# One root and one reciprocal for two tiles of h, a first x tile loaded alone, and new orders on all engines

## The diff under test

Tiles 0 and 1, and tiles 2 and 3, share one root (GpSimd) and one reciprocal (VectorE) of h's scales; tiles 4 to 7 keep their own. The first x tile is loaded alone on SyncE's queue, the second by ScalarE's. Steps change engines:

| step | before | after |
|---|---|---|
| centring of x | POOL 0, 4, 6, 7; ACT 1, 2, 5; DVE 3 | POOL 0, 6; ACT 1, 2, 4, 7; DVE 3, 5 |
| halving of x, of ctx (first half) | ACT; DVE | DVE; ACT |
| rounding of the up weights | ACT | POOL |
| moves of transposed weights, 0 and 5 of six | DVE | ACT |
| centring of x1 | POOL 0, 1, 6; ACT 2, 4, 5, 7 | POOL 1, 5; ACT 0, 2, 4, 6, 7 |
| rounding of x1, by batch | ACT 0, 1, 2; POOL 3 | ACT 0, 1, 3; DVE 2 |
| weighting of h | POOL 0, 1, 2, 4 to 7; DVE 3 | POOL 0, 1, 2, 4, 5, 7; DVE 3, 6 |
| rounding of h | ACT 0, 1, 4, 5, 6; POOL 2; DVE 3, 7 | ACT 1, 3, 5, 6; POOL 0, 2, 4; DVE 7 |
| moves of x1's transposed tiles (q2T) | ACT 0, 1, 3; DVE 2 | ACT 0, 1, 2; DVE 3 |
| moves of h's transposed tiles (q3T) | ACT 0, 1, 2, 4, 5, 6; DVE 3, 7 | ACT 0, 1, 2, 3, 5, 6; DVE 4, 7 |

All five lists get a new order. Cut to its core, with GpSimd's list in full:

```diff
+        PAIRED = (0, 1)
+
+        def tiles3(t):
+            return slice(t - t % J, t - t % J + J) if t // J in PAIRED else slice(t, t + 1)
+
+        def rooted(t):
+            return t + 1 - sum(b in PAIRED for b in range(t // J + 1)) + (t // J in PAIRED and t % J == 0)
+
         def scaled3(t):
-            return S3 * (t + 1) + (t in SPLIT)
+            paired = sum(b in PAIRED for b in range(t // J))
+            return S3 * tiles3(t).stop - paired - (t // J in PAIRED) + (t in SPLIT)

...
+            def load_x_tile(j):
+                sp.dma_start(x_sb[:, j, :], x_v[:, 0, j]).then_inc(d_x[0], 16)
+
...
-            load_x(0)
+            load_x_tile(0)
...
             def root_3(t):
-                pool.wait_ge(s_sumsq, t + 1)
-                pool.tensor_tensor(m3[:, t, 1:2], sumsq[:, t:t + 1], half[:, t:t + 1], ALU.pow).then_inc(s_rms, 1)
+                ts = tiles3(t)
+                pool.wait_ge(s_sumsq, ts.stop)
+                pool.tensor_tensor(m3[:, ts, 1], sumsq[:, ts], half[:, ts], ALU.pow).then_inc(s_rms, 1)
...
             x_gains(0)
-            centre_x(4)
+            ctx_gain(0)
             scale_ctx(0)
-            ctx_gain(0)
+            centre_x(6)
             attn_gain(0)
+            root_1(1)
+            scale_ctx(1)
+            weight_unit(GATE)
+            round_weights(UP)
+            x_gains(1)
+            scale_x(1)
             attn_gain(1)
-            centre_x(6)
-            centre_x(7)
-            root_1(1)
-            weight_unit(GATE)
-            scale_ctx(1)
-            scale_x(1)
-            centre_x1(0)
+            centre_x1(1)
             ctx_gain(1)
             weight_unit(UP)
-            centre_x1(1)
+            attn_gain(2)
             root_2(0)
             weight_unit(DOWN)
-            x_gains(1)
-            attn_gain(2)
+            attn_gain(3)
             round_weights(DOWN)
+            root_2(1)
             row_scales(0)
-            root_2(1)
-            attn_gain(3)
             ternary(DOWN)
             row_scales(1)
             add_x(6)
+            centre_x1(5)
             root_2(2)
             add_x(7)
             weigh_h(0)
-            root_3(0)
+            weigh_h(1)
             row_scales(2)
-            centre_x1(6)
-            weigh_h(1)
+            root_3(1)
             root_2(3)
-            root_3(1)
             weigh_h(2)
-            root_3(2)
+            quant_3(0)
             down_gains(0)
-            quant_2(3)
+            root_3(3)
             row_scales(3)
             weigh_h(4)
-            root_3(3)
+            quant_3(2)
+            weigh_h(5)
             down_gains(1)
             root_3(4)
-            weigh_h(5)
             down_gains(2)
             root_3(5)
-            quant_3(2)
             down_gains(3)
-            weigh_h(6)
+            quant_3(4)
             root_3(6)
             weigh_h(7)
-            root_3(7)
             down_gains(4)
             down_gains(5)
+            root_3(7)
             down_gains(6)
+            down_gains(7)
             add_x1(1)
-            down_gains(7)
             add_x1(2)
...
         @block.scalar
         def _(act):
+            act.dma_start(x_sb[:, 1, :], x_v[:, 0, 1]).then_inc(d_x_second, 16)
...
             def row_max3(t):
-                dve.wait_ge(s_rms, t + 1)
+                dve.wait_ge(s_rms, rooted(t))
                 dve.wait_ge(s_amax3, t + 1)
                 dve.tensor_scalar(m3[:, t, 0:1], amax3[:, t:t + 1], 1.0 / QP, m3[:, t, 1:2], ALU.mult,
                                   ALU.max).then_inc(s_scale3, 1)
 
             def row_invert3(t):
                 dve.wait_ge(s_scale3, scaled3(t) - 1)
-                dve.reciprocal(inv3[:, t, :], m3[:, t, :]).then_inc(s_scale3, 1)
+                ts = tiles3(t)
+                dve.reciprocal(inv3[:, ts, :], m3[:, ts, :]).then_inc(s_scale3, 1)
```

More of the change, by code:

```diff
@@ L183, in flamingo_gated_block @@
         d_x = [sem(f"x_loaded{b}") for b in range(B)]
+        d_x_second = sem("x_second_tile_loaded")
         d_ctx = [sem(f"ctx_loaded{i}") for i in range(2)]
@@ L439, in centre_x1 @@
                                    ALU.add).then_inc(s_x1c[t], 1)
[L441 to L449, removed]
             def row_scales(b):
@@ L595, in abs_sum @@
                 act.activation(w_junk[:, :], w_sb[w][:, :], ACT.Abs, accum_out=w_abs[:, w:w + 1]).then_inc(s_wabs, 1)
[L597 to L602, removed]
             def move_x(i):
@@ L665, in quant_3 @@
             def quant_3(t):
-                act.wait_ge(s_scale3, S3 * (t + 1))
+                act.wait_ge(s_scale3, scaled3(t))
                 act.wait_ge(s_hw[t], 1)
@@ L688, in _ @@
             ctx_diagonal(0)
-            halve_x(0)
-            centre_x(5)
             gates_tanh()
+            centre_x(4)
             abs_sum(GATE)
+            halve_ctx(0)
+            ctx_diagonal(1)
+            abs_sum(UP)
+            centre_x(7)
             move_x(0)
-            abs_sum(UP)
-            ctx_diagonal(1)
             move_ctx(0)
             abs_sum(DOWN)
-            round_weights(UP)
+            move_weights(0)
             halve_ctx(1)
             move_weights(1)
+            centre_x1(0)
             move_weights(2)
@@ L704, in _ @@
             move_ctx(1)
+            quant_2(0)
             centre_x1(2)
-            quant_2(0)
             move_x(1)
             move_q2(0)
-            quant_2(1)
             gate(0)
             part_attn(6)
+            quant_2(1)
+            part_attn(7)
             centre_x1(4)
-            part_attn(7)
-            centre_x1(5)
-            move_q2(1)
             square_sum(0)
             gate(1)
-            quant_2(2)
+            move_q2(1)
+            centre_x1(6)
             move_weights(4)
             gate(2)
+            square_sum(1)
+            move_q2(2)
+            gate(3)
             centre_x1(7)
-            square_sum(1)
-            gate(3)
+            move_weights(5)
             square_sum(2)
-            quant_3(0)
             gate(4)
+            move_down_sums()
             square_sum(3)
-            move_down_sums()
+            quant_2(3)
+            gate(5)
+            quant_3(1)
             move_q3(0)
-            gate(5)
-            move_q2(3)
             square_sum(4)
-            quant_3(1)
+            move_q3(1)
             gate(6)
-            move_q3(1)
+            quant_3(3)
             square_sum(5)
+            move_q3(2)
             gate(7)
@@ L739, in _ @@
             square_sum(6)
-            move_q3(2)
-            quant_3(4)
+            move_q3(3)
             scale_down(2)
             quant_3(5)
-            move_q3(4)
             square_sum(7)
+            quant_3(6)
             move_q3(5)
-            quant_3(6)
             move_q3(6)
@@ L754, in x_stats @@
                     dve.wait_ge(d_x[t // J], 16)
+                elif t == 1:
+                    dve.wait_ge(d_x_second, 16)
                 dve.bn_stats(bn[:, t, :], x_sb[:, t, :]).then_inc(s_bn, 1)
@@ L783, in x_invert, with halve_x @@
                 dve.reciprocal(x_inv[:, ts, :], x_m[:, ts, :]).then_inc(s_xscale, 1)
[L785 to L789, removed]
+            def halve_x(i):
+                ts = slice(i * HT, (i + 1) * HT)
+                dve.wait_ge(s_xv[i], 1)
+                dve.tensor_scalar(x_parts[:, i, 0], x_v8[:, ts, :], 0.5, None, ALU.mult,
+                                  saturate=False).then_inc(s_xhalf[i], 1)
             def small_x(i):
@@ L859, in ternary @@
                                   ALU.max).then_inc(s_wtern[w], 1)
-            def move_weights(n):
-                dve.wait_ge(s_wT, n + 1)
-                dve.tensor_copy(wT_dst[n], ps_wT[n]).then_inc(s_wTs[n], 1)
             def add_attn(t):
@@ L914, in row_invert2, with quant_2 @@
                 dve.reciprocal(inv2[:, ps, :], m2[:, ps, :]).then_inc(s_scale2, 1)
+            def quant_2(b):
+                dve.wait_ge(s_scale2, S2 * (b + 1))
+                wait_all(dve, s_x1c, range(b * J, (b + 1) * J))
+                if b >= 2:
+                    dve.wait_ge(s_q2p, b - 1)
+                for j in range(J):
+                    t = b * J + j
+                    dve.tensor_scalar(q2[:, b % 2, j, :], x1c[:, t, :], inv2[:, t, 0:1], MAGIC, ALU.mult,
+                                      ALU.add).then_inc(s_q2[b], 1)
             def move_q2(b):
@@ L951, in row_invert3 @@
                 dve.wait_ge(s_scale3, scaled3(t) - 1)
-                dve.reciprocal(inv3[:, t, :], m3[:, t, :]).then_inc(s_scale3, 1)
+                ts = tiles3(t)
+                dve.reciprocal(inv3[:, ts, :], m3[:, ts, :]).then_inc(s_scale3, 1)
             def quant_3(t):
-                dve.wait_ge(s_scale3, S3 * (t + 1))
+                dve.wait_ge(s_scale3, scaled3(t))
                 dve.wait_ge(s_hw[t], 1)
@@ L989, in _ @@
             x_stats(5)
+            x_aggr(4)
             ctx_column_max(0)
+            halve_x(0)
             small_x(0)
```

(108 more changed lines are left out.)

## What the kernel has to compute

```python
def layernorm(x): return (x - mean(x)) / sqrt(var(x) + 1e-5)          # over the last axis
def fp8_blocks(x): ...    # amax of each block of 128 -> scale to 448, round to fp8 e4m3, scale back
def act_quant(x):         # per row
    s = 127 / max(amax(abs(x)), 1e-5); return round(x * s) / s
def weight_quant(w):      # one scale for the whole matrix, values -1, 0, 1
    s = 1 / max(mean(abs(w)), 1e-5); return clip(round(w * s), -1, 1) / s
def bit_linear(x, w): return act_quant(x) @ weight_quant(w).T

# x, ctx: (4, 256, 256) f32; w_gate, w_up: (1024, 256); w_down: (256, 1024)
attn = fp8_blocks(layernorm(x)) @ fp8_blocks_128x128(ctx).T
x1 = x + tanh(g_xattn) * attn
n = layernorm(x1)
h = silu(bit_linear(n, w_gate)) * bit_linear(n, w_up)
h = ln_weight * h / sqrt(mean(h * h) + 1e-6)
out = x1 + tanh(g_ffn) * bit_linear(h, w_down)
```

## Where the time went without the edit

| what | value |
|---|---|
| median of 3 runs (lowest, highest) | 75.1 us (74.93, 75.11) |
| the profiled execution: its own time, its span | 74.97 us, 73.2 us |
| VectorE (DVE) busy | 63.5 us, 87% |
| GpSimd (POOL) busy | 61.4 us, 84% |
| ScalarE (ACT) busy | 54.6 us, 75% |
| TensorE (PE) busy | 49.6 us, 68% |
| the chain that ended last, by engine | POOL 35%, DVE 30%, issue 19%, PE 5%, DMA 4%, ACT 3% |

### One profiled run, no edit

How to read it: one execution, slowest core, us unless ns; L and a number is a source line. 1 busy time by engine, 2 the same in 40 slices (tenths; PEclk the granted TensorE clock), 3 DMA queues, 4 the chain that set the end, 5 groups by cost and what they waited for, 6 DMA issues and landing times.

```text
span 73.2 us, 1385 instructions
## 1 busy us (share of the span) xinstructions
PE 49.6 (68%) x400; PEld 33.6 (46%) x400; DVE 63.5 (87%) x156; ACT 54.6 (75%) x80; POOL 61.4 (84%) x92
## 2 busy tenths in 40 slices
PE   0000147996853799956873996997979789886850
PEld 0000027975740688922421742562735346774730
DVE  0198999989999999969999999999999998969850
ACT  6040063899999895987999999999999968995000
POOL 6836749999799989989699999999999999999500
PEclk9999999999999555699999999999999999999999
DMA  0888999999200000000000000000000000000392
GB/s 11 287 239 311 327 344 365 349 401 405 112 0 4 0 9 4 0 0 0 0 0 0 4 0 9 0 0 0 0 0 0 0 0 4 9 0 0 143 347 83
DMA packets 4859, 6.90 MB, mean 94 GB/s; under 512 B 244, under 2 KB 3572, under 8 KB 4852
## 3 DMA queue, kind: packets, MB, share of 16 engines
q1 hardware_dynamic: 4852, 6.82, 27.2%
HBM read 5.77 MB, written 1.05 MB: 93 GB/s over the span
## 4 chain that ended last, share of the span: by engine, by line
POOL 35%; DVE 30%; issue 19%; PE 5%; DMA 4%; ACT 3%; DVEq 1%; POOLq 1%
POOL hw L465 10%; DVE h L929 4%; DMA x_sb<-in_x_dram 4%; POOL m L434 3%; DVE x_amax L769 3%; DVE amax L941 3%; DVE x L881 3%; POOL c_gain L393 3%; POOL m L469 3%; DVE q L959 2%; POOL x1c L438 2%; POOL x_v L375 2%; DVE bn L755 2%; POOL x_unit L454 2%; POOL gain L406 2%
## 5 line engine op out<-in xcount | busy, mean ns | idle before, releaser
L465 POOL TENSOR_TENSOR hw<-h,lnw 128x1024 f32<-128x1024 f32 x7 | 15.8, 2260 | 0.0
L929 DVE SCALAR_TENSOR_TENSOR h<-ps_u,row_scale,silu 128x1024 f32<-128x1024 f32 x8 | 10.2, 1279 | 0.2 <-issue 0.2
L941 DVE TENSOR_REDUCE amax<-hw 128x1 f32<-128x1024 f32 x8 | 9.7, 1207 | 0.6 <-POOL hw L465 0.6
L1215 PE MATMUL ps_u<-wuT,q2T 128*128 128x512 f16 x32 | 8.2, 377 | 2.5 <-DVE h L929 2.5
L654 ACT ACTIVATE silu<-ps_g,row_scale 128x1024 f32<-128x1024 f32 x8 | 8.9, 1109 | 0.1
L662 ACT ACTIVATE h_sq<-h 128x1025 f16<-128x1025 f32 x8 | 8.5, 1058 | 0.0
L1215 PE MATMUL ps_g<-wgT,q2T 128*128 128x512 f16 x32 | 8.2, 379 | 0.2
L1122 PE MATMUL ps_x<-ident_f,c_pmax 128*32 128x128 f32 x4 | 1.2, 414 | 8.8 <-DVE c_pmax L817 8.8
L1266 PE MATMUL ps_d<-wdT,q3T 128*128 128x256 f16 x48 | 6.2, 273 | 0.7 <-DVE q3T L966 0.3
L755 DVE BATCH_NORM_STATS2 bn<-x_sb 128x6 f32<-128x256 f32 x8 | 3.1, 409 | 3.4 <-DMA x_sb<-in_x_dram 3.4
L1215 PEld LDWEIGHTS ps_u<-wuT,q2T 128*128 128x128 f16 x32 | 2.6, 96 | 7.0 <-issue 5.0
(11 more groups left out here) (130 smaller groups left out, 159.3 us busy)
## 6 DMA issues: line engine op xcount, KB each, us to landing
x_sb<-in_x_dram SPq DMA_DIRECT2D x4, 256.0 KB, 3.9
ctx_sb<-in_ctx_dram SPq DMA_DIRECT2D x2, 512.0 KB, 5.6
wg_sb<-in_L_ffn_w_gate_dram SPq DMA_DIRECT2D x1, 1024.0 KB, 8.9
wu_sb<-in_L_ffn_w_up_dram SPq DMA_DIRECT2D x1, 1024.0 KB, 11.3
wd_sb<-in_L_ffn_w_down_dram SPq DMA_DIRECT2D x1, 1024.0 KB, 12.4
out_dram<-y SPq DMA_DIRECT2D x3, 256.0 KB, 2.1
lnw<-in_L_ffn_ln_weight_dram SPq DMA_DIRECT2D x1, 512.0 KB, 9.8
out_dram<-y SPq DMA_DIRECT2D x2, 128.0 KB, 1.8
```

The costliest lines, as they stand in the source:

```text
L465: pool.tensor_tensor(hw[:, t % HW_BUFS, :], h[:, t % 3, 0:F], lnw[:, :], ALU.mult).then_inc(s_hw[t], 1)
L929: dve.scalar_tensor_tensor(h[:, t % 3, 0:F], ps_u[:, :], row_scale[:, t, UP:UP + 1], silu[:, t % 2, :], ALU.mult, ALU.mult).then_inc(s_h, 1)
L941: dve.tensor_reduce(amax3[:, t:t + 1], hw[:, t % HW_BUFS, :], AX.X, ALU.max, apply_absolute_value=True).then_inc(s_amax3, 1)
L1215: last = pe.matmul(ps[:, c * BANK:(c + 1) * BANK], q2T[:, (t // J) % 2, t % J, k, :], wT[:, k, c * BANK:(c + 1) * BANK], start=(k == 0), s ...
```

## Forecast, written ahead of the run

GpSimd was taken to pace the second half, with VectorE becoming the limit after the change; 75.1 us less 0.7 us there and 0.2 us at the first load gave 74.2 us, range 73.3 to 75.7 us.

## On the chip

Run time went up by 3.3%.

The kernel takes 77.55 us (median of 6 runs, 76.82 to 78.19) where the kernel before takes 74.94 us (74.80 to 75.11, 6 runs): slower, by a ratio of 1.0328 (95% interval 1.0298 to 1.0357). Medians are over all runs, while ratios and their intervals leave out runs over 1.5% above the fastest of the same kernel (here the longest), so the two can differ a little.

A forecast was written before the change was run, and what follows sets the result against it.

The forecast's parts named there:

- The step that failed: Second half: VectorE takes tile 6's weighting (1.22 us) and an x1 rounding, gives up other pieces; work about the same.
- The gain behind it: Second half, tiles of h: GpSimd has 2.1 us less work, VectorE's 1.0 us gap caps the gain; 0.7 us counted.
- The first load: Start of the kernel: half as many bytes of x land some 0.3 us sooner, of which 0.2 us counted.
- The strongest way to the other side: Before second-half attention: up-weight rounding (1.97 us) on GpSimd delays it 0.6 us, kernel 75.7 us; slower overall given 0.24.
- The pairing: Tiles of h: shared root makes tile 0 wait for tile 1's sum of squares, but its rounding already waits longer.

## Review

### Why the prediction was wrong

- **Main cause.** The change moved the rounding of batch 2 of x1 from ScalarE to VectorE and set it right behind the product of tile 1 of h, whose end also releases GpSimd's 2.35 us weighting of that tile. The first of the two roundings took 0.345 us; the second could not run beside the weighting and took 2.464 us. With one added wait, so that the weighting starts after both roundings, they took 0.345 us each, and the kernel 75.61 us in place of 77.55 us: 1.94 of the 2.61 us that were lost. With the rounding back on ScalarE it took 75.64 us. Below, this meeting of the two instructions is the collision.
- **The step that failed** is that VectorE's work stays about the same when it takes the weighting of tile 6 and a rounding of x1 and gives up other pieces. The rounding was counted at its own length. It took 2.72 us for the pair, 2.11 us more than when it met nothing. From the first product of h to VectorE's last rounding, VectorE was busy for 29.02 us in the kernel before, 31.23 us in the kernel after and 29.24 us with the wait: about the same only where the two don't meet. What bounded the stage was not only the sum of each engine's work but which instructions of two engines meet.
- **The gain behind it: of the way forecast, smaller in size.** 0.7 us was expected from 2.1 us less work on GpSimd, with VectorE as the new limit. From the first product of h to VectorE's last rounding, the kernel before took 30.39 us (36.55 to 66.94), the kernel after 32.03 us (38.04 to 70.07), and with the collision taken out by the wait 29.99 us (37.47 to 67.46): 0.40 us less than before, 0.23 us less with the rounding on ScalarE (37.08 to 67.24, 30.16 us). That is one trace of each, so a hint at the size and no more. VectorE's gaps in this stretch fell from 1.37 us to 0.75 us with the wait. GpSimd's work in this stretch fell by 1.5 us (29.68 to 28.14 us with the wait) and not by 2.1: two shared roots save 0.8 us and not 1.1 us, and its instructions beside VectorE's weightings of h took longer (the last section has them).
- **The first load** was to give 0.2 us. VectorE started at 3.31 us instead of 3.42 us in the profiled runs, 0.11 us. But with the same loading it started at 3.55 us in the run with the wait, 3.56 us with the rounding on ScalarE and 3.43 us with a root for each tile: no gain is shown, and the first product of h came 1.49 us later.
- **The strongest way to the other side** was named as the rounding of the up weights on GpSimd, ahead of the scaling of the second half of x, with attention 0.6 us later and the kernel at 75.7 us. The scaling did come later, 23.94 us against 21.69 us, and the first addition of attention for the second half 34.21 us against 33.35 us. But attention was late before that rounding could matter: the rounding starts at 21.40 us, and the very first addition came at 21.73 us against 19.91 us. With the collision taken out the kernel takes close to 75.7 us, but most of that delay is there ahead of the rounding (last point), so this path is not shown. The main loss was elsewhere, and so the time lay outside the range.
- **The pairing** (one root for two tiles) was expected to hold nothing up, and held up nothing that shows. With its own root for each tile, and the collision taken out, the kernel took 75.66 us (ratio 1.0030 to 1.0118) against 75.61 us (1.0068 to 1.0108) with shared roots.
- **What stays open** is how the remaining 0.63 us (75.61 against 74.98 us of the kernel before on the same chip) divides. In the traces it arises ahead of the first product of h: 37.47 us with the wait and 37.08 us with the rounding on ScalarE, against 36.55 us. Most of the delay is there when TensorE begins to transpose the first half of ctx, at 16.48 us with the wait against 15.73 us before. Two things end just ahead of it in the kernel after: ScalarE's halving of ctx with what VectorE makes of it, and the spreading of the second half's maxima, which TensorE's new order puts first; both wait for ScalarE's 1.9 us sum of the gate weights. With the halving back on VectorE and the collision taken out the kernel took 75.23 us, but with intervals that overlap (1.0014 to 1.0087 against 1.0068 to 1.0108); with TensorE's old order as well it took 77.27 us. From the transposes to the first product of h it took 20.82 us before, 20.99 us with the wait and 20.23 us with the rounding on ScalarE, in a run at the full clock. In the other two a stretch at the lower granted clock (1.2 of 2.4 GHz) falls in between, on different products. In the kernel after, the clock was 0.81 on average between 33.0 and 41.8 us, and the first four gate products, which the path waits for, took 1.89 us instead of 1.04 us; in the kernel before it was 0.74 on average between 20 and 33 us, in the transposes. The rounding of the up weights was not tried by itself, since ScalarE would have had to take its 2 us.

### What to carry to other kernels

Before a simple one-input instruction on float32 tiles moves to VectorE, look at what GpSimd runs at that moment: what one event sets going on both engines meets. The price here was 2.46 us, about the length of the other's instruction (2.35 us), and not the 0.345 us of its own. In a trace, look for one instruction whose longest run is several times its shortest (345 and 2,464 ns here) and for the other engine's instruction that ends at the same time; the idle columns did not show it here. A wait that orders the two, short one first, cost GpSimd 0.5 us of idle time and gave the kernel 1.94 us.

### What the runs showed of the hardware

GpSimd's instructions took longer too where they ran beside VectorE's weightings; no run here takes these meetings apart. In the kernel after, the rounding of tile 0 of h began at 52.23 us, inside VectorE's weighting of tile 3, a product of two tiles in on-chip memory, and took 1.92 us; the other two took 1.11 and 1.12 us. Beside VectorE's weighting of tile 6 (62.84 to 64.05 us), which the change moved there from GpSimd, an instruction of one number per row (`down_gain`) took 1.46 us, where the shortest of its kind took 0.34 us. If the weighting held it up, the move cost GpSimd 1.1 us of the 2.26 us that it was to save. VectorE first, then GpSimd:

```profile
51.97 1.20 DVE L942 TENSOR_TENSOR hw<-h,lnw 128x1024 f32<-128x1024 f32 x1
...
52.23 1.92 POOL L487 TENSOR_SCALAR q<-hw,inv 128x1024 f32<-128x1024 f32 x1 [0.73 <-DVE inv L958]
...
57.89 1.11 POOL L487 TENSOR_SCALAR q<-hw,inv 128x1024 f32<-128x1024 f32 x1
...
62.81 1.46 POOL L479 TENSOR_SCALAR down_gain<-m,inv,w_unit 128x1 f32<-128x1 f32 x1
...
64.29 1.12 POOL L487 TENSOR_SCALAR q<-hw,inv 128x1024 f32<-128x1024 f32 x1
```

What had not been expected is that two instructions in a row on VectorE did not keep GpSimd out: its weighting got in between the first rounding and the second, with no wait between the two in VectorE's list, and the second paid for all of it.
